# Norms of the second attention moved out of a stage of their own and into the expert stage ahead of it

## The edit

The preparation stage is removed. Its loads are issued at the start of the expert stage. The context norm is made by ScalarE with activations of one tile each, between pair 0 and pair 1; only the inverse and one multiplication stay on VectorE. The low parts of layer 1's weights and of the context are made by GpSimd between the low parts of the last three pairs. The norm at the start of the expert stage goes by groups of four tiles, with the statistics instructions (bn_stats, bn_aggr). The two norms of the rows at the end become one, with an adjusted variance, and go by the same groups as the rows come from the last pair. bout is added by GpSimd in the second attention.

```diff
+def statistics(dve, chain, src, stats, moments, tiles):
+    for t in tiles:
+        ins = dve.bn_stats(stats[:, t, :], src[:, t, :])
+    chain.then(ins)
+    for t in tiles:
+        ins = dve.bn_aggr(moments[:, t, :], stats[:, t, :])
+    chain.then(ins)
+
+def normed(dve, out, src, moments, inv, tiles):
+    for t in tiles:
+        ins = dve.tensor_scalar(out[:, t, :], src[:, t, :], moments[:, t, 0:1], inv[:, t:t + 1], ALU.subtract, ALU.mult)
+    return ins
...
 # GpSimd, expert stage
+            def weight_low(n):
+                lo, whole, hi, at = pieces[n]
+                pool.wait_ge(ctx_steps, 6)
+                nc.gpsimd.tensor_tensor(lo[:, at:at + 512], whole[:, at:at + 512], hi[:, at:at + 512], ALU.subtract)
+            def context_low(g):
+                cols = slice(CH * g, CH * g + CH)
+                pool.wait_ge(ctx_taken, 2 * g + 2)
+                nc.gpsimd.tensor_tensor(keep["ctx_lo"][:, cols], ctx_turned[:, cols], keep["ctx_hi"][:, cols], ALU.subtract)
...
-            pair(PAIRS // 2, PAIRS, 0)
+            pair(PAIRS // 2 - 1, PAIRS - 2, 0, [(weight_low, n) for n in range(3)])
+            pair(PAIRS // 2, PAIRS - 1, 1, [(weight_low, n) for n in range(3, 6)])
+            pair(PAIRS // 2, PAIRS, 0, [(context_low, g) for g in range(4)])
...
 # TensorE, expert stage
             pair(0, 0, 0, routed=False)
+            pe.wait_ge(gate_taken, NCH)
+            pe.wait_ge(up_taken, NCH)
+            for g in range(4):
+                pe.wait_ge(ctx_done, g + 1)
+                if g == 3:
+                    pe.wait_ge(ctx_taken, 2)
+                for i in range(4):
+                    mm = pe.transpose(ring[g % 3][:, P * i:P * i + P], ctx_nrm[:, 4 * g + i, :], ident32[:])
+                mm.then_inc(ctx_ready, 1)
             pe.wait_ge(parts_done, 1)
...
+            pe.wait_ge(ctx_taken, 8)
             pair(0, 1, 1)
...
+            down(PAIRS, 0, NCH - 2)
+            pe.wait_ge(up_taken, NCH * (PAIRS + 1))
+            turn_back(0)
+            turn_back(1)
+            down(PAIRS, 0, NCH - 1)
+            turn_back(2)
+            turn_back(3)
+            for g in range(4):
+                pe.wait_ge(norm_done, 4 + g + 1)
+                for i in range(4):
+                    mm = pe.transpose(ring[g][:, P * i:P * i + P], nrm[:, 4 * g + i, :], ident32[:])
+                mm.then_inc(turned, 1)
...
 # ScalarE, behind the SiLUs of pair 0
+            act.wait_ge(layer1_in, 112)
+            for t in range(NT):
+                ins = act.activation(ctx_nrm[:, t, :], ctx_rows[:, t, :], ACT.Copy, accum_out=ctx_sum[:, t:t + 1])
+            ins.then_inc(ctx_steps, 1)
+            act.wait_ge(ctx_steps, 1)
+            act.mul(ctx_shift[:], ctx_sum[:], -1.0 / D).then_inc(ctx_steps, 1)
+            act.wait_ge(ctx_steps, 2)
+            for t in range(NT):
+                ins = act.activation(ctx_nrm[:, t, :], ctx_rows[:, t, :], ACT.Square, bias=ctx_shift[:, t:t + 1], accum_out=ctx_var[:, t:t + 1])
+            ins.then_inc(ctx_steps, 1)
+            act.wait_ge(ctx_steps, 3)
+            act.wait_ge(eps_mask, 1)
+            act.activation(ctx_var[:], ctx_var[:], ACT.Sqrt, bias=eps[:], scale=1.0 / D).then_inc(ctx_steps, 1)
+            act.copy(wq_hi[:], wq[:]).then_inc(ctx_steps, 1)
+            act.copy(wkv_hi[:], wkv[:]).then_inc(ctx_steps, 1)
+            act.wait_ge(ctx_inverse, 2)
+            for t in range(NT):
+                ins = act.activation(ctx_nrm[:, t, :], ctx_rows[:, t, :], ACT.Identity, bias=ctx_shift[:, t:t + 1], scale=ctx_inv[:, t:t + 1])
+                if t % 4 == 3:
+                    ins.then_inc(ctx_done, 1)
+            for g in range(4):
+                cols = slice(CH * g, CH * g + CH)
+                act.wait_ge(ctx_ready, g + 1)
+                for out in (keep["ctx_hi"], ctx_turned):
+                    act.activation(out[:, cols], ring[g % 3][:], ACT.Identity, bias=norm_w[:, 1:2], scale=norm_w[:, 0:1]).then_inc(ctx_taken, 1)
...
 # ScalarE, the end
+            outcome(0)
+            outcome(1)
+            high(PAIRS, NCH - 1)
+            outcome(2)
+            root(4)
+            outcome(3)
+            root(5)
+            root(6)
+            take_latents(0)
+            take_latents(1)
+            root(7)
+            take_latents(2)
+            take_latents(3)
...
 # VectorE, the start: the norm of the expert stage by groups
-            inv = layer_norm_all(dve, chain, centred, squared, var_done, root_done, xr, nrm, squares, small, 2)
-            dve.tensor_tensor(nrm[:], nrm[:], bc(inv, (P, NT, D), 2), ALU.mult).then_inc(norm_done, 1)
+            centre(0)
+            centre(1)
+            norm(0)
+            centre(2)
+            norm(1)
...
+            low(0)
+            centre(3)
+            norm(2)
+            low(1)
+            norm(3)
+            low(2)
+            low(3)
...
             pick(choice, E0, TOPK, picked)
+            dve.wait_ge(ctx_steps, 4)
+            dve.reciprocal(ctx_inv[:], ctx_var[:]).then_inc(ctx_inverse, 1)
+            dve.wait_ge(ctx_inverse, 1)
+            dve.tensor_tensor(ctx_shift[:], ctx_shift[:], ctx_inv[:], ALU.mult).then_inc(ctx_inverse, 1)
             chain.then(dve.tensor_tensor(combine[:], score[:], picked[:], ALU.mult))
...
 # VectorE, the end: rows, statistics and norm of the latents by groups
+            def centre_latents(g):
+                tiles = slice(4 * g, 4 * g + 4)
+                dve.wait_ge(y_added, g + 1)
+                statistics(dve, chain, xr, stats, moments, tiles_of(g))
+                dve.tensor_scalar(var[:, tiles], moments[:, tiles, 1], 1.0 + EPS, EPS * EPS, ALU.mult, ALU.add).then_inc(var_done, 1)
+            def norm_latents(g):
+                tiles = slice(4 * g, 4 * g + 4)
+                dve.wait_ge(root_done, 4 + g + 1)
+                chain.then(dve.reciprocal(inv[:, tiles], var[:, tiles]))
+                normed(dve, nrm, xr, moments, inv, tiles_of(g)).then_inc(norm_done, 1)
+            def low_latents(g):
+                cols = slice(CH * g, CH * g + CH)
+                dve.wait_ge(hi_done, 4 + 2 * g + 2)
+                dve.tensor_tensor(keep["lat_lo"][:, cols], lat_turned[:, cols], keep["lat_hi"][:, cols], ALU.subtract)
+            add(0)
+            centre_latents(0)
+            add(1)
+            centre_latents(1)
+            norm_latents(0)
+            add(2)
+            centre_latents(2)
+            norm_latents(1)
+            low_latents(0)
+            add(3)
+            centre_latents(3)
+            norm_latents(2)
+            low_latents(1)
+            norm_latents(3)
+            low_latents(2)
+            low_latents(3)
...
 # GpSimd, second attention
+            pool.wait_ge(keep["bout_in"], 16)
+            for g in range(4):
+                rows = xr[:, 4 * g:4 * g + 4, :]
+                nc.gpsimd.tensor_tensor(rows, rows, bc(keep["bout"][:], (P, 4, D), 1), ALU.add).then_inc(biased, 1)
```

More of the change, by code:

```diff
@@ L601 @@
 HIDDEN_SCALE = 16.0
+H1 = 16
+D1 = 64
+HU = H1 // 2
+PU = HU // 2
+NK1 = 2 * S
+KT = NK1 // P
+MASK1 = D1
+MROW1 = 96
 LAG0 = 2
@@ L651, in experts_layer0 @@
         y_t = sb("y_t", [P, T], F32)
+        ctx_rows, ctx_nrm = sb("ctx_rows", [P, NT, D], F32), sb("ctx_nrm", [P, NT, D], F32)
+        ctx_sum, ctx_shift, ctx_var, ctx_inv = (sb(n, [P, NT], F32) for n in ("ctx_sum", "ctx_shift", "ctx_var", "ctx_inv"))
+        ctx_turned, lat_turned = sb("ctx_turned", [P, T], F32), sb("lat_turned", [P, T], F32)
+        wq, wkv = sb("wq", [P, H1 * D1], F32), sb("wkv", [P, 2 * H1 * D1], F32)
+        wq_hi, wq_lo, wkv_hi, wkv_lo = (keep[n] for n in ("wq_hi", "wq_lo", "wkv_hi", "wkv_lo"))
+        norm_w, eps = sb("norm_w", [P, 4], F32), sb("eps", [P, 1], F32)
+        q_gain, k_gain = sb("q_gain", [P, D1], F32), sb("k_gain", [P, D1], F32)
+        mask8, mask_bias = sb("mask8", [B, S], U8), sb("mask_bias", [B, S], F16)
         acc = psum("acc", [P, T])
@@ L685, in _ @@
             load(1, 1)
+            sp.dma_start(ctx_rows[:], io["ctx_rows"]).then_inc(layer1_in, 16)
+            sp.dma_start(wq[:], io["wq1"]).then_inc(layer1_in, 16)
+            sp.dma_start(wkv[:], io["wkv1"]).then_inc(layer1_in, 16)
+            sp.dma_start(mask8[:], io["mask8"]).then_inc(layer1_in, 16)
+            sp.dma_start(norm_w[:], io["norm_w"]).then_inc(layer1_in, 16)
+            sp.dma_start(q_gain[:], io["q_gain"].partition_broadcast(P)).then_inc(layer1_in, 16)
+            sp.dma_start(k_gain[:], io["k_gain"].partition_broadcast(P)).then_inc(layer1_in, 16)
+            sp.dma_start(keep["bout"][:], io["bout"].partition_broadcast(P)).then_inc(keep["bout_in"], 16)
+            sp.dma_start(keep["wout"][:], io["wout"]).then_inc(keep["wout_in"], 16)
             with sp.Fori(0, PAIRS // 2 - 1) as j:
@@ L693, in _ @@
             load(PAIRS, 0)
+            sp.wait_ge(eps_mask, 2)
+            sp.dma_start(io["mask_bias"], mask_bias[:]).then_inc(mask_out, 16)
+            sp.wait_ge(mask_out, 16)
         @block.gpsimd
```

(123 more changed lines are left out.)

36 lines of the change are left out of this document (16 added, 20 removed).

## The computation

```python
# end of layer 0: 32 experts of width 64, six per row, and one shared expert
x = x + attention0(layernorm(x), ctx)
x = x + experts0(layernorm(x))                 # sigmoid routing in groups, top 6 of 32

# layer 1: attention over [context rows, the rows themselves], 16 heads of 64
latents = layernorm(x)                         # the norm ahead of every block
xn = layernorm(ctx, ln_x_g, ln_x_b)
ln = layernorm(latents, ln_l_g, ln_l_b)        # normed a second time
q  = ln @ Wq
kv = concat([xn @ Wkv, ln @ Wkv], axis=1)
q, k = rmsnorm(q, qn_g) * scale, rmsnorm(k, kn_g)
x = x + softmax(q k^T + mask) v @ Wout + bout

# experts of layer 1: top 1 of 8, with a capacity
x = x + experts1(layernorm(x))
```

## Where the time went without the edit

| what | value |
| --- | --- |
| median of the runs | 1289.62 us |
| profiled execution, its own time | 1291.8 us |
| its span | 1290.0 us |
| mean granted clock of TensorE | 0.894 of full speed |
| busy: PE, DVE, ACT, POOL | 947.8, 947.0, 771.4, 574.5 us |
| slices 15 and 16 of 40 (451.5 to 516.0 us) | PE 2 and 1 tenths, DVE 5 and 8, ACT 2 and 2, POOL 3 and 2; granted clock 5 and 5 tenths |

### One profiled run, no edit

One profiled execution on the slowest core, in us unless ns is written; L12 is line 12 of the kernel. 1 busy time (PEld: TensorE's weight loads), 2 busy tenths in 40 slices (PEclk: granted clock), 3 DMA queues, 4 the chain that ended last, 5 costly groups with the idle time before them and its releaser, 6 DMA issues. The chain is left out here.

```text
span 1290.0 us, 25599 instructions
## 1 busy us (share of the span) xinstructions
PE 947.8 (73%) x9394; PEld 614.5 (48%) x9394; DVE 947.0 (73%) x1851; ACT 771.4 (60%) x1404; POOL 574.5 (45%) x501
## 2 busy tenths in 40 slices
PE   3478888644999921558888888888888988627646
PEld 2145555422444420125666656666665666514335
DVE  7579899667666668448888887888888886358931
ACT  3157776641555522529989898988989896441022
POOL 2100000032777730537767676776767674220326
PEclk8689999776999955759999999999999999868969
DMA  5401110010000020011111111111111111140040
GB/s 236 71 12 17 15 26 0 7 33 4 22 24 24 6 102 1 1 29 22 27 26 27 27 26 27 26 26 19 26 18 26 25 24 22 30 196 1 33 132 29
DMA packets 73837, 46.57 MB, mean 36 GB/s; under 512 B 55057, under 2 KB 70912, under 8 KB 72647
## 3 DMA queue, kind: packets, MB, share of 16 engines
q1 hardware_dynamic: 72296, 42.40, 13.5%
q0 software_dynamic: 1440, 2.82, 0.6%
HBM read 26.52 MB, written 8.77 MB: 27 GB/s over the span
## 5 line engine op out<-in xcount | busy, mean ns | idle before, releaser
L1384 POOL TENSOR_TENSOR e_p_lo<-e_probs,e_p_hi 128x1024 f16<-128x1024 f32 x64 | 136.3, 2129 | 127.3 <-ACT e_probs L1677 127.3
L1732 DVE TENSOR_REDUCE e_neg_max<-e_row_scores 128x1 f32<-128x512 f32 x256 | 169.6, 683 | 12.5 <-PE e_row_scores L1456 10.9
L1675 ACT ACTIVATE e_p_hi<-e_scores 128x512 f16<-128x512 f32 x256 | 153.3, 599 | 34.5 <-PE e_scores L1560 32.3
L1367 POOL TENSOR_TENSOR e_raw<-e_raw,e_inv 128x512 f32<-128x512 f32 x96 | 98.9, 1043 | 70.0 <-DVE e_inv L1717 70.0
L1559 PE MATMUL e_scores<-e_q_stack,e_k_stack 128*128 128x256 f16 x512 | 125.1, 274 | 6.1 <-DVE e_p_lo L1737 5.8
L1560 PE MATMUL e_scores<-e_q_high,e_k_high 128*128 128x256 f16 x512 | 125.1, 274 | 0.0
L1379 POOL TENSOR_TENSOR e_natural<-e_raw,e_natural 128x512 f16<-128x512 f32 x96 | 109.3, 1159 | 9.9 <-ACT e_natural L1606 9.9
L717 POOL TENSOR_TENSOR c_h_lo<-c_hidden,c_h_hi 128x512 f16<-128x512 f32 x68 | 78.9, 1160 | 75.5 <-ACT c_h_hi L836 74.1
L1472 PE MATMUL e_mix<-e_v_cols,e_p_hi 128*128 128x65 f16 x1024 | 107.1, 192 | 4.4 <-POOL e_p_lo L1384 3.3
L1473 PE MATMUL e_mix<-e_v_cols,e_p_hi 128*128 128x64 f16 x1024 | 107.2, 195 | 0.0
L1474 PE MATMUL e_mix<-e_v_cols,e_p_lo 128*128 128x65 f16 x1024 | 106.7, 191 | 0.0
(11 more groups left out here) (367 smaller groups left out, 2851.2 us busy)
## 6 DMA issues: line engine op xcount, KB each, us to landing
e_k_high<-e_k_stack SPq DMA_DIRECT2D x64, 128.0 KB, 2.7
e_q_high<-e_q_stack SPq DMA_DIRECT2D x32, 128.0 KB, 2.6
w<-in_w SPq DMA_DIRECT2D x2, 2048.0 KB, 9.8
c_w<-in_w SPq DMA_DIRECT2D x17, 192.0 KB, 2.3
placed_scratch<-in_no_rows SPq DMA_DIRECT2D x1, 2313.0 KB, 16.4
a_mask_q<-in_mask_q SPq DMA_DIRECT2D x1, 2048.0 KB, 10.3
a_mask_k<-in_mask_k SPq DMA_DIRECT2D x1, 2048.0 KB, 14.7
parts_scratch<-a_parts SPq DMA_DIRECT2D x2, 1024.0 KB, 4.0
```

The costliest lines, as they stand in the source:

```text
L1367: nc.gpsimd.tensor_tensor(raw[par][:, j], raw[par][:, j], bc(inv[:, HU * j:HU * j + HU], (P, HU, D1), 2), ALU.mult).then_inc(normed, 1)
L1384: nc.gpsimd.tensor_tensor(p_lo[buf][i][:], probs[i][:], p_hi[buf][i][:], ALU.subtract).then_inc(lo_done[i], 1)
L1675: act.activation(p_hi[p % 2][i][:, at, :], scores[n % SBANKS][:], ACT.Exp).then_inc(exp_done, 1)
L1732: dve.tensor_reduce(neg_max[buf][:, 2 * i + qt:2 * i + qt + 1], row_scores[qt % RBANKS][:], AX.X, ALU.max, negate=True).then_inc(max_done, 1)
```

## Measured

Faster: a run takes 3.2% less time than it did.

The changed kernel takes 1247.68 us (median of four runs, 1247.16 to 1251.59) against 1290.26 us before: a ratio of 0.9677, 95% interval 0.9651 to 0.9704. The forecast was 1244 us with a range of 1236 to 1255 us.

A forecast was written before the change was run, and what follows sets the result against it. Bound, where the change acts, by one serial stage that no long work covers. Minus 47, plus 3, plus 2 to 3 and minus 3 us: net about minus 45, so 1244 us, with 1236 to 1255 holding 8 times in 10.

The forecast's parts named there:

- This stretch: End of expert stage: VectorE keeps some 18 us of work, second attention starts near 471 to 473, minus 47 us.
- The routing: Before the second pair: TensorE waits for ScalarE's context norm, plus 1 to 5 us, likeliest plus 3.
- ScalarE's work: Context norm in the routing: 48 short activations at 0.3 to 0.45 us, eight takes, a table load, 24 to 31 us.
- The last pairs: Last expert pairs: GpSimd's ten subtractions at 1.15 us meet 1.01 us idle per chunk and weight splits, plus 2 to 3.
- The start: Start of the expert stage: the first norm, 254.15 to 271.4 us, runs by groups of four tiles, minus 3 us.
- The strongest way to be wrong: Second attention: TensorE with less rest gets a lower clock throughout; 8% would eat all the gain, giving 1295 us.
- the additions of bout: Made on GpSimd: they lie in a wait, with no cost given.

## Looking back

### Why the prediction was right

The forecast of 1244 us rested on four terms: about 47 us off the end of the expert stage, 3 us lost in the routing, 2 to 3 lost in the last pairs of experts, 3 us gained at the start of the stage. Measured were 42.6 us between the medians (1290.26 to 1247.68) and 43.8 us between the two profiled spans.

**The main cause** is that a serial stage, in which VectorE made three norms in wide passes (over 2,048 columns) while TensorE mostly stood, no longer lies between the last expert and the second attention. From the last multiplication of the expert loop to the first product of the second attention it was 68.15 us before and 21.03 us after, 47.12 us less. Put back by steps, this splits in three:

| step | the stretch | worth |
| --- | --- | --- |
| the kernel before | 68.15 us | |
| context norm, its load and bout moved, the rows' two norms in wide passes as before | 38.08 us | 30.07 us |
| one norm with an adjusted variance in place of the two, still in wide passes | 25.88 us | 12.20 us |
| that norm in four groups with statistics instructions, each step for all groups in turn | 20.44 us | 5.44 us |
| the change itself: the steps of the groups interleaved as the rows come | 21.03 us | -0.59 us |

The whole times follow: 1290.67, 1265.83, 1253.95, 1247.70 and 1247.68 us; the first step is smaller there (24.84 us), since the other moves cost some 4 us elsewhere (3.43 + 2.01 - 1.47). The largest step is mostly work that was hidden, not saved. By the trace of before, it held a wait of 5.23 us for the load of the context, 12.1 us of passes of the context norm, 7.0 us of its takes (copies out of PSUM) and subtractions on VectorE (506.70 to 513.67), 3.6 us in which a small operation of VectorE stood beside a GpSimd subtraction, and 2.3 us for adding bout; these are 30.2 us, and what else differs in the two traces cancels. On ScalarE the three passes of the context norm take 17.3 us instead of VectorE's 12.1, and with takes and casts and a wait of 2.23 us they last 29.5 us; that costs little, because ScalarE had waited 30.05 us in the routing. The second step is work saved. Of what follows, the interleaving that the change is written around gives nothing. The step of 5.44 us bundles groups and statistics instructions, and no run parted them; in the traces 1.63 us of it lie in the norm itself and 3.70 behind it, where transposes and takes of the first groups have already run under the normalisation of the next.

**This stretch** was forecast to lose 47 us by counting VectorE's work that remains, and the count held: 1.4 us for the statistics of a group (0.87, 0.38 and 0.17) against an estimate of 1.5, 1.3 us for its normalisation with the inverse (0.17 and 1.11) against 0.9, 18.5 us from the first addition to the last subtraction against 18. Of the 18.5 us, 2.4 are waits for ScalarE's takes. The start of the second attention came at 475.23 us, not 471 to 473, because the last multiplication of the loop began 3.08 us later than before (454.20 instead of 451.12), which is the sum of the other terms and of 0.89 us gained in the stages ahead.

**The routing** was forecast to give back 3 us because ScalarE's context norm would end after VectorE's routing. From the sigmoid of the routing scores to the first SiLU of the second pair it was 39.13 us before (272.92 to 312.05) and 42.56 us after (270.56 to 313.12): 3.43 us. The forecast had TensorE wait for ScalarE, and it does, but by two queues that it did not name. Before and after, the second pair waits for the routing weights that TensorE turns. In the changed kernel VectorE has their parts ready at 304.38 us, and TensorE turns them from 307.91, since the context's last transposition stands ahead and waits until 307.03 for ScalarE to free a bank: 3.53 us lost, against 0.06 before (306.68 to 306.74). With the inverse of the context norm put between the two long passes of the second selection, and nothing else moved, the stage reached that SiLU 2.25 us sooner after its start (57.61 instead of 59.86 us). So the larger part of the loss comes from a place in VectorE's queue: ScalarE had waited 2.23 us for two operations of 0.25 and 0.17 us behind the selection. The rest, 1.12 us from the sigmoid on, matches the 1.21 us by which that run still turned the routing weights late. No run turned them ahead of the context; since TensorE also waits for ScalarE's last take (310.88 us) before the second pair's first product (311.62), that alone could have brought at most some 0.7 us, by an estimate from these two times. That the size of 3 us came out is therefore in part luck.

ScalarE's work was forecast at 24 to 31 us, and it lasted 29.5, or 27.3 without the wait. The operations that the forecast lists come to some 20 to 28 us by its own prices (48 at 0.3 to 0.45, eight takes at 0.60, a table load of 1.28); the two casts of the weights, 2.9 us, close the gap. The short activations were estimated at 0.3 to 0.45 us. They took 0.30 us (sums), 0.40 us (squares with a bias per partition) and 0.39 us from one to the next (normalisations, 6.26 us for 16); the readings of the accumulator are 0.19 us each but lie under the next activation. The Trainium skill, "ScalarE: Activation LUTs", section "What ACT_TABLE_LOAD costs", gives 186 ns + 0.833 ns per column for an activation with constants and some 93 ns more for each operand read per partition; for 128 columns that is 0.29 and 0.39 us, and the trace agrees for the sums and the squares.

**The last pairs** were forecast 2 to 3 us longer because GpSimd's ten extra subtractions (1.16 us each) would not fit into its idle time. To the last multiplication the loop took 2.01 us more (139.07 to 141.08 us from the first SiLU of the second pair). With the ten made during the routing, where GpSimd waits, the three longer steps of the last pairs (2.18 us in excess) were gone, and TensorE's wait for the low parts fell from 3.2 to 1.1 us. The loop took only 1.18 us less in that run's profile, because TensorE's clock rose later in it: twelve slow products at the start of the second pair instead of seven, some 1 us. The whole time, 1246.99 us, lies 0.7 us below that of the changed kernel, within the scatter of the runs.

**The start** was over-rated: the norm by groups was to save 3 us and saved 1.47 (18.77 us before from the start of the stage to the sigmoid, 17.30 after). The trace shows VectorE busy for most of it with the groups' short operations, and waiting 1.14 us for ScalarE's cast ahead of the last low part; no run took this apart, so the cause stays open.

**The strongest way to be wrong**, a second attention at a lower clock, did not happen: from its first product to the end of the program it was 770.73 us before and 770.97 us after, both at a granted clock of 0.92 of full speed. Nor did the additions of bout show there, which put 4.9 us more work on GpSimd. The forecast's price of 8% on the second attention rests on no run; on its 606 us it would be 48 us, some 1293 us and not 1295.

The end stretch, the routing, the loop, the start, the rest of the program and 0.89 us from the stages ahead add up: -47.12 + 3.43 + 2.01 - 1.47 + 0.24 (from the first product of the second attention to the end) - 0.89 = -43.80 us, the difference of the spans.

### What to carry to other kernels

Work that feeds a later stage and depends on nothing of this one belongs in the longest wait of an engine that can do it, even if that engine is slower at it: here 29.5 us of ScalarE's time, in place of 30 us on the path, cost 3.4 us, and some 2.3 of those for two short operations queued behind a long one on VectorE; GpSimd's part of the moved work cost 2.0 more. Look at the queue of every engine that such moved work passes through, not at its load. Of a change made of several ideas, put them back one at a time: here the interleaving by groups, the most intricate part, was worth nothing beside the groups and statistics instructions.

### What the runs showed of the hardware

TensorE's clock rose from its lower level (1.2 GHz) to its upper one (2.4 GHz) at different distances from the first product of the second pair, on the same work: after 7 products of 0.63 us, 3.0 us from the first, in the changed kernel; after 11, 4.7 us, with the two wide norms at the end; after 12, 5.1 us, with GpSimd's subtractions moved and again with the inverse moved. Ahead of it TensorE had been busy for 6.35 of 31.1 us of the routing (280.5 to 311.6), at a granted clock of 0.55, in the changed kernel. So the loop's length can differ by 1 us between runs whose loops are the same; whether the edits moved the rise, or chance did, is not shown. The Trainium skill, "TensorE: Matmul & The Clock Gate", section "What's actually happening", says that the number of slow products at a start differs between runs of one kernel; these are single profiles of different kernels and agree with that, without showing it for one kernel.

A small operation on VectorE was held up by GpSimd. Before, one over 16 columns that takes 0.17 us elsewhere took 3.81 us and ended with a GpSimd subtraction of 2,048 columns that had begun just ahead of it:

```profile
478.05 4.05 POOL L1007 TENSOR_TENSOR wkv_lo<-d_wkv,wkv_hi 128x2048 f16<-128x2048 f32 x1
478.33 3.81 DVE L76 TENSOR_SCALAR d_small<-d_small 128x16 f32<-128x16 f32 x1
```

After, the scaling of the gains at the end of the loop takes 1.05 us beside a GpSimd subtraction (454.90 to 456.06 us):

```profile
455.06 1.05 DVE L1134 TENSOR_SCALAR qk_gain<-qk_gain 128x64 f32<-128x64 f32 x1
```

and 0.20 us in the run in which GpSimd's subtractions had been moved away:

```profile
453.83 0.20 DVE L1136 TENSOR_SCALAR qk_gain<-qk_gain 128x64 f32<-128x64 f32 x1
```

The Trainium skill, "SBUF — State Buffer", section "SBUF: two separate sides", says that the two engines share one pair of ports as an exclusive lock held for a whole instruction, between GpSimd's instructions and those of VectorE that run in a mode of two ports or read two inputs from SBUF while GpSimd's reads SBUF. These lines agree with it, but the trace does not show the mode of these operations. In the old stage the wait went the other way too: a GpSimd subtraction of 1,024 columns that began at 474.50 us took 3.59 us, not about half of the 4.05 us of 2,048 columns, and VectorE's multiplication of two inputs, begun ahead of it, ended at 476.09. VectorE's reduction at 476.01 us ran beside it in 2.28 us and was not held up. So 3.6 us of the old stage look like such a wait, and they went with it.
